# A three-layer decoder block: the triangular inverse of the first layer stays in two halves, and the off-diagonal block is applied to values

## The edit

The corner of the inverse is not formed. `half_y`, the copy of its result into `y_full`, and the tile `x64` with the transpose (`below_32`) and the GpSimd copies that filled it are gone. `u` of a chunk is now made in two steps. `u_halves` multiplies the two diagonal 64x64 blocks of the inverse with the two halves of `v`, on rows 0 to 63 and 64 to 127; ScalarE copies the upper half of the result to `u`. `u_lower` multiplies `z3` by that upper half and adds it to the lower half in the same PSUM bank, and ScalarE copies the lower half. The order on TensorE after it:

```diff
-                half_y(b)
+                u_halves(b, par, 0)
                 if behind:
                     project_out(pb, 0, 1)
-                u_first(b, par)
+                u_lower(b, 0)
                 if behind:
                     project_out(pb, 1, 0, keys)
                 state(b, par)
...
-                u_second(b, par)
+                u_halves(b, par, 1)
                 output_first(b, par)
+                u_lower(b, 1)
                 if ahead > 1:
                     project_k(mb_, par, 0, 1, (sgs, b))
                 output_second(b, par)
```

TensorE's new functions in place of `half_y`, `u_first` and `u_second`:

```diff
+            def u_halves(b, par, c):
+
+                if c == 0:
+                    after(pe, merge_cp, b, CP_Y2 + 1)
+                    after(pe, y_diags, b)
+                    after(pe, vc, b, 2)
+                else:
+                    after(pe, w1d, b)
                 stand_alone(pe)
...
                 for hh in range(H1):
                     o = slice(hh * P, (hh + 1) * P)
-                    last = pe.matmul(bank[4][:, o], y_full[:, hh, :], v[:, par, 0, o], start=True, stop=True)
+                    for rows, more in ((slice(0, HALF), False), (slice(HALF, P), True)):
+                        last = pe.matmul(bank[4][rows, o], y_full[rows, c * H1 + hh, rows], v[rows, par, c, o], 
+                                         start=hh == 0 or not more, stop=not more)
                 last.then_inc(tail.sem, 1)
...
+            def u_lower(b, c):
+
+                if c == 0:
+                    after(pe, merge_cp, b, CP_Z3)
+                after(pe, us, b, 2 * c + 1)
+                stand_alone(pe)
+                for hh in range(H1):
+                    o = slice(hh * P, (hh + 1) * P)
+                    last = pe.matmul(bank[4][HALF:P, o], z3[:, c * H1 + hh, :], u[0:HALF, c, o], start=False, stop=hh == H1 - 1)
+                last.then_inc(tail.sem, 1)
```

ScalarE, VectorE and GpSimd:

```diff
-            def copy_u(b, k, out, src):
-                after(act, tail, b, k)
-                if k == 1:
+            def copy_u(b, c, low):
+                after(act, tail, b, (U_LOW if low else U_HALVES)[c])
+                if c == 0 and not low:
                     after(act, tail, b, back=1)
-                act.activation(out, src, ACT.Copy).then_inc(us.sem, 1)
+                rows = slice(HALF, P) if low else slice(0, HALF)
+                act.activation(u[rows, c, :], bank[4][rows, :], ACT.Copy).then_inc(us.sem, 1)
...
-                copy_merge(b, HALF_Y, y_full[0:HALF, :, HALF:P], part(6, slice(0, HALF), HALF))
-                copy_u(b, 1, u[:, 0, :], bank[4][:, :])
-                copy_u(b, 4, u[:, 1, :], bank[4][:, :])
+                copy_u(b, 0, False)
+                copy_u(b, 0, True)
+                copy_u(b, 1, False)
+                copy_u(b, 1, True)
                 out_square(b, 0)
...
-            def below_32(b):
-                after(dve, merge_cp, b, CP_Y2)
-                after(dve, merge_mm, b, HALF_Y, 1)
-                dve.transpose(x64[quad(1), :, quad(0)], y_full[quad(0), :, quad(1)]).then_inc(blocks.sem, 1)
...
-                after(pool, blocks, b, IS_X32)
-                after(pool, merge_mm, b, HALF_Y, 1)
-                for q in range(2):
-                    after(pool, x_diags, b, q)
-                    stand_alone(pool)
-                    pool.tensor_copy(x64[quad(q), :, quad(q)], x32[quad(q), :, :]).then_inc(x_diags.sem, 1)
-                after(pool, x_diags, b)
```

More of the change, by code:

```diff
@@ L149, in delta_layer @@
         y_full = sb("y_full", [P, NC * H1, P])
-        x64 = sb("x64", [HALF, NC * H1, HALF])
         z3 = sb("z3", [HALF, NC * H1, HALF])
@@ L173, in delta_layer @@
         gp = sig("gp", 2 * NC)
-        merge_mm = sig("merge_mm", 10)
-        XE, XE_T, XEX, XEX_T, QUAD_Z, QUAD_Y, HALF_Z, HALF_Y = 1, 2, 3, 4, 5, 7, 9, 10
-        tail = sig("tail", 6)
+        merge_mm = sig("merge_mm", 9)
+        XE, XE_T, XEX, XEX_T, QUAD_Z, QUAD_Y, HALF_Z = 1, 2, 3, 4, 5, 7, 9
+        tail = sig("tail", 8)
+        U_HALVES, U_LOW, STATE, KEY_STATE, OUTPUT = (1, 5), (2, 7), 3, 4, (6, 8)
         at_tr = sig("at_tr", NC)
@@ L188, in delta_layer @@
         x16s = sig("x16s", 1)
-        merge_cp = sig("merge_cp", 9)
-        CP_Z1, CP_Z1T, CP_D1, CP_Z2, CP_Y2, CP_Z3, CP_Y3 = 1, 2, 3, 4, 6, 8, 9
-        us = sig("us", NC)
+        merge_cp = sig("merge_cp", 8)
+        CP_Z1, CP_Z1T, CP_D1, CP_Z2, CP_Y2, CP_Z3 = 1, 2, 3, 4, 6, 8
+        us = sig("us", 2 * NC)
         osqs = sig("osqs", NC)
@@ L199, in delta_layer @@
         subst = sig("subst", 2 * SB)
-        blocks = sig("blocks", 4)
-        IS_Y16, IS_Y32, IS_X32, IS_X21 = 1, 2, 3, 4
+        blocks = sig("blocks", 3)
+        IS_Y16, IS_Y32, IS_X32 = 1, 2, 3
         s_s = sig("s", 1)
@@ L213, in delta_layer @@
         y_diags = sig("y_diags", QUADS)
-        x_diags = sig("x_diags", 2)
         rrs = sig("rrs", 2 * NC)
@@ L462, in half_z @@
                 last.then_inc(merge_mm.sem, 1)
[L464 to L467, removed]
-                stand_alone(pe)
[L469 to L476, removed]
+            def u_halves(b, par, c):
[5 more added lines that the diff above has]
+                    after(pe, w1d, b)
+                stand_alone(pe)
                 for hh in range(H1):
                     o = slice(hh * P, (hh + 1) * P)
-                    last = pe.matmul(bank[4][:, o], y_full[:, hh, :], v[:, par, 0, o], start=True, stop=True)
+                    for rows, more in ((slice(0, HALF), False), (slice(HALF, P), True)):
[10 more added lines that the diff above has]
+                    last = pe.matmul(bank[4][HALF:P, o], z3[:, c * H1 + hh, :], u[0:HALF, c, o], start=False, stop=hh == H1 - 1)
                 last.then_inc(tail.sem, 1)
             def state(b, par):
-                after(pe, us, b, 1)
+                after(pe, us, b, 2)
                 for pr in range(PAIRS):
@@ L496, in key_state @@
                 last.then_inc(tail.sem, 1)
[L498 to L503, removed]
             def output_first(b, par):
@@ L513, in output_second @@
             def output_second(b, par):
-                after(pe, us, b, 2)
+                after(pe, us, b)
                 for pr in range(PAIRS):
@@ L565, in step @@
                 whole, first, rest = range(KT), range(KT // 2), range(KT // 2, KT)
-                project_v(b, par, 0, 0, whole, (us, b, NC, 1))
+                project_v(b, par, 0, 0, whole, (us, b, 2 * NC, 1))
                 if ahead:
@@ L701, in part @@
                 return bank[bk][rows, 0:NC * H1 * n].rearrange("p (g n) -> p g n", n=n)
-            def copy_u(b, k, out, src):
-                after(act, tail, b, k)
-                if k == 1:
+            def copy_u(b, c, low):
+                after(act, tail, b, (U_LOW if low else U_HALVES)[c])
+                if c == 0 and not low:
                     after(act, tail, b, back=1)
-                act.activation(out, src, ACT.Copy).then_inc(us.sem, 1)
+                rows = slice(HALF, P) if low else slice(0, HALF)
+                act.activation(u[rows, c, :], bank[4][rows, :], ACT.Copy).then_inc(us.sem, 1)
             def out_square(b, c):
-                after(act, tail, b, 5 + c)
+                after(act, tail, b, OUTPUT[c])
                 after(act, at_tr, b, c + 1, 1)
@@ L743, in _ @@
             copy_gram(b0, 0, 1)
-            act.wait_ge(zeros, 4)
+            act.wait_ge(zeros, 3)
             below_16(b0, 0)
@@ L774, in step @@
                 copy_v(b, par, 1)
-                after(act, tail, b, 4, 1)
+                after(act, tail, b, U_HALVES[1], 1)
                 copy_merge(b, QUAD_Y, y_full[quad(0), :, quad(1)], part(5, quad(0), W), -1.0)
@@ L782, in step @@
                 gate_silu(b, par, 1)
+                after(act, tail, b, U_LOW[1], 1)
                 copy_merge(b, HALF_Z, z3[:, :, :], part(5, slice(0, HALF), HALF), -1.0)
@@ L869, in blocks_32 @@
                 after(dve, blocks, b, IS_Y32)
-                after(dve, x_diags, b, back=1)
+                after(dve, merge_mm, b, QUAD_Y + 1, 1)
                 dve.transpose(x32[:, :, :], y32[:, :, :]).then_inc(blocks.sem, 1)
-            def below_32(b):
-                after(dve, merge_cp, b, CP_Y2)
-                after(dve, merge_mm, b, HALF_Y, 1)
-                dve.transpose(x64[quad(1), :, quad(0)], y_full[quad(0), :, quad(1)]).then_inc(blocks.sem, 1)
             def copy_state(b):
-                after(dve, tail, b, 2)
-                after(dve, tail, b, 6, 1)
+                after(dve, tail, b, STATE)
+                after(dve, tail, b, back=1)
                 dve.tensor_tensor(s[:, :].rearrange("p (g n) -> p g n", g=PAIRS), bank[5][:, :].rearrange("p (g n) -> p g n", g=PAIRS),
@@ L884, in rest_of_v @@
             def rest_of_v(b, par):
-                after(dve, tail, b, 3)
+                after(dve, tail, b, KEY_STATE)
                 after(dve, vc, b, 2)
@@ L978, in step @@
                     att_low(pb, 0)
-                below_32(b)
                 if behind:
```

(8 more changed lines are left out.)

## The program it belongs to

```python
def step(S, xs):
    qc, kc, vc, bc = xs
    kb = kc * bc[:, None]
    A = jnp.tril(kb @ kc.T, -1)
    U = solve_triangular(eye + A, vc * bc[:, None] - kb @ S, lower=True)
    o = qc @ S + jnp.tril(qc @ kc.T) @ U
    return (S + kc.T @ U, o)
```

## Where the time went without the edit

| what | value |
|---|---|
| time, median of 3 runs | 1855.16 us (1855.08 to 1858.58) |
| the profiled execution's own time | 1858.83 us |
| span of its profile | 1857.0 us |
| TensorE (PE) busy | 1714.7 us, 92% of the span |
| VectorE (DVE) busy | 1108.4 us, 60% |
| ScalarE (ACT) busy | 651.2 us, 35% |
| GpSimd (POOL) busy | 405.4 us, 22% |
| mean granted TensorE clock | 0.965 of full speed |

### Profiler output for the unedited kernel

The page is one execution under the profiler, slowest core; times in us unless marked ns, Lnnn a source line. Parts: engine busy times, 40 slices in busy tenths (PEclk is TensorE's granted clock), DMA queues, the critical chain, the costliest instruction groups (busy, mean ns, idle before and its releaser), DMA issues. The chain is left out here.

```text
span 1857.0 us, 35942 instructions
## 1 busy us (share of the span) xinstructions
PE 1714.7 (92%) x12392; PEld 1340.4 (72%) x12392; DVE 1108.4 (60%) x2217; ACT 651.2 (35%) x1353; POOL 405.4 (22%) x618
## 2 busy tenths in 40 slices
PE   3699999999999975899999999999869999999998
PEld 2588778888788755677778777777556777777775
DVE  4677777777877644577777778777634223332333
ACT  4344455444454323333543444344232111111110
POOL 2234333334333222121221222122200000000000
PEclk7899999999999987899999999999879999999999
DMA  4102112112111115444635453554071011101100
GB/s 156 21 19 64 45 41 54 40 41 66 40 42 43 30 37 174 102 119 118 150 98 131 120 137 101 126 134 106 13 245 45 1 45 45 45 0 45 46 23 23
DMA packets 164442, 136.08 MB, mean 73 GB/s; under 512 B 64576, under 2 KB 134400, under 8 KB 164352
## 3 DMA queue, kind: packets, MB, share of 16 engines
q1 hardware_dynamic: 164352, 135.02, 26.7%
HBM read 56.78 MB, written 27.33 MB: 45 GB/s over the span
## 5 line engine op out<-in xcount | busy, mean ns | idle before, releaser
L2010 DVE TENSOR_SCALAR f_hq<-f_bank,f_b 128x512 fp8e4<-128x512 f32 x64 | 48.0, 751 | 279.5 <-PE f_bank L94 279.5
L92 PE MATMUL f_bank<-f_xt_hi,f_w 128*128 128x512 f32 x512 | 203.6, 398 | 1.5 <-DVE f_xt_lo L2001 1.5
L93 PE MATMUL f_bank<-f_xt_lo,f_w 128*128 128x512 f32 x512 | 203.7, 398 | 0.0
L94 PE MATMUL f_bank<-f_xt_hi,f_w 128*128 128x512 f32 x512 | 203.2, 397 | 0.0
L1629 DVE TENSOR_REDUCE c_mx<-c_bank 128x2 f32<-128x512 f32 x256 | 165.6, 686 | 36.4 <-PE c_bank L1379 35.1
L1964 ACT ACTIVATE f_hq<-f_bank,f_b 128x512 fp8e4<-128x512 f32 x64 | 44.0, 687 | 359.8 <-PE f_bank L94 359.8
L1544 ACT ACTIVATE c_pt<-c_bank 128x512 f32<-128x512 f32 x256 | 132.2, 613 | 90.7 <-PE c_bank L1396 90.7
L1644 DVE RECIPROCAL c_rec<-c_bank 128x256 f32<-128x256 f32 x64 | 112.5, 1758 | 54.3 <-PE c_bank L1412 52.7
L92 PEld LDWEIGHTS f_bank<-f_xt_hi,f_w 128*128 128x128 f32 x512 | 96.6, 189 | 26.4 <-issue 1.9
L1924 PE MATMUL f_bank<-f_w,f_hq 128*128 128x512 fp8e4 x512 | 113.0, 379 | 1.1 <-DVE f_w L2053 1.1
L93 PEld LDWEIGHTS f_bank<-f_xt_lo,f_w 128*128 128x128 f32 x512 | 96.7, 189 | 23.6
(11 more groups left out here) (222 smaller groups left out, 4191.7 us busy)
## 6 DMA issues: line engine op xcount, KB each, us to landing
c_kst<-c_k_hi SPq DMA_DIRECT2D x128, 128.0 KB, 2.3
c_qst<-c_q_hi SPq DMA_DIRECT2D x128, 128.0 KB, 3.4
d_xt<-in_xt SPq DMA_DIRECT2D x16, 518.0 KB, 3.8
d_xn<-in_x SPq DMA_DIRECT2D x16, 512.0 KB, 3.8
x_scratch<-d_x SPq DMA_DIRECT2D x16, 512.0 KB
c_xr<-x_scratch SPq DMA_DIRECT2D x16, 512.0 KB, 5.6
c_kst<-c_k_lo SPq DMA_DIRECT2D x64, 128.0 KB, 2.3
c_qst<-c_q_lo SPq DMA_DIRECT2D x64, 128.0 KB, 3.4
```

Source lines behind the costliest of these rows:

```text
L92: pe.matmul(out, lhi, rhi, start=first, stop=False)
L93: pe.matmul(out, lhi, rlo, start=False, stop=False)
L94: return pe.matmul(out, llo, rhi, start=False, stop=last)
L2010: dve.tensor_scalar(hq[:, m, :], bank[m % 4][:, :], b1[:, m:m + 1], 0.0, ALU.add, ALU.max, saturate=False)\
```

## Measured

The kernel now needs 1.7% more time.

The kernel after took 1888.41 us (median; 1887.32 to 1889.32), the kernel before 1855.78 us beside it: a ratio of 1.0173, 95% interval 1.0155 to 1.019. So it is slower by 32.6 us, about 2.0 us for each of the 16 batches. The forecast was 1868 us, in a range that ended at 1880.

The account below looks back on a forecast made before the run. TensorE's time in the first layer was taken as the bound: -1.07 + 0.2 + 1.78 + 0.1 = +1.0 us a batch, +16 us in 16 batches, with -5 and +2 together +13 us: 1868 us, range 1858 to 1880.

Parts of the forecast that it names:

- What bounds the kernel, and the direction: First layer: TensorE time added or taken counts, 16 times over; +1.0 us a batch; slower 0.78.
- The two halves overlap, 0.95 to 1.05 us a chunk: Full u product cut into two halves: 16 instructions of 128 columns, overlapping on separate parts of the array.
- The +0.1 us each: Extra TensorE time for each chunk's u product in halves, over 0.89 us for the full block; +0.2 us a batch.
- The lower product, 0.89 us: Added on TensorE twice a batch: 8 instructions at 111 ns, nothing beside them; +1.78 us a batch.
- the 0.1 allowed: Wait of the second lower product for the copy of u's upper half: +0.1 us a batch.
- Waits behind the merge shrink, -5 us: Some waits behind the merge shrink by what TensorE is late: perhaps -5 us in all.
- The last two batches, +2 us for a round trip that no projection hides: The last two batches have no projections to hide the extra round trip through ScalarE: +2 us.
- The removal of the corner's product, -1.07 us a batch: TensorE no longer runs the corner's product in each batch: -1.07 us; engines freed elsewhere do not set the pace.
- The other side, 1837 us: All small products overlap at 36 ns: halves 0.58, lower product 0.29 us, a batch loses 1.1 us; faster had chance 0.11.

Follow-up runs that it names:

- the run with the wait of 2.11: The kernel before with the first chunk's output square on ScalarE delayed until the next but one batch's query projection is done: 1885.28 us, against 1865.58 us before.

## Looking back

### Why the prediction was right in direction and wrong in size

The change makes the kernel slower by 32.6 us (1855.78 to 1888.41 us), because TensorE is what the first layer runs on, and the two lower products cost it more than the corner's product that they replace. In each batch the new products take 2.04 us (halves) and 2.03 us (lower), the old ones 1.07 us (corner) and 1.71 us (full `u`), so 1.29 us more, or 20.6 us in 16 batches. The switch between 64x64 products and others adds 0.36 us a batch (5.8 us): 0.25 at the pieces of projections and 0.11 at the first chunk's output product. The remaining 0.34 us (5.4 us) is waiting: 0.17 for the copy of `u`'s upper half, and 0.17 that TensorE's idle time grew.

The prediction added up to +13 us, 19.6 us too little. The products, and the wait for the copy between them, were priced too low by 0.81 us a batch (13 us). Another 0.48 us (7.7 us) is idle time that was to shrink and grew; against these stand 2 us that were set down for the last two batches and did not come. The second copy of `u` on ScalarE pushes the square of the first chunk's output back, and VectorE stands still for up to 1.9 us a batch. Moving that square one place up gave back 13.5 us (1874.91 us). In twelve batches TensorE's idle time fell by 6.4 us, where the change had added 2.0, so most of this is a gain that the change could have had, more than a part of its loss.

- **What bounds the kernel, and the direction: right.** With four lower products a chunk added to the kernel before, and no new wait or copy, it went from 1856.8 to 1893.4 us. Time on TensorE is paid nearly in full.
- **The two halves overlap, 0.95 to 1.05 us a chunk: right.** 16 instructions take 1.02 us in the trace of after (the two of a pair start 6 to 7 ns apart, the pairs 0.11 us), and with the two halves put into the kernel before and nothing else changed in its order the loss was 9.2 us; one after the other they would have been about twice as long. The +0.1 us each was counted from 0.89 us, the dearer of the two full products; the other took 0.81. The Trainium skill, in "TensorE: Matmul & The Clock Gate", section "Part 3: Packing small matmuls — row/col tiling", says that matmuls on different tiles of the array run concurrently; this trace agrees, 16 instructions of 128 columns in 1.02 us on two tiles against 8 in 1.01 us on one.
- **The lower product, 0.89 us: too small, it takes 1.01.** The price per instruction (111 ns) was read off a group of 128x128 products between others of the same shape, and inside the new group it holds: the starts are 0.11 us apart. But the first instruction takes 0.16 us and the last 0.20 us to the next start. A group of 64x64 products pays at its ends, and so do its neighbours. The weight loads show how; the first line is the second chunk's full `u` product before, the others are the first chunk's lower product, the output product and the second chunk's lower product after:

```profile
332.22 0.98 PEld L502 LDWEIGHTS d_bank<-d_v,d_y_full 128*128 128x128 f32 x8
```

```profile
337.02 0.84 PEld L487 LDWEIGHTS d_bank<-d_u,d_z 64*64 64x64 f32 x8 [0.37 <-issue]
345.22 0.97 PEld L511 LDWEIGHTS d_bank<-d_u,d_pt 128*128 128x128 f32 x8 [0.17 <-issue]
346.31 0.84 PEld L487 LDWEIGHTS d_bank<-d_u,d_z 64*64 64x64 f32 x8
```

  Before, the loads start 0.12 us ahead of their products (332.22 against 332.34), under the product in front; at the start of a 64x64 group and right behind one they start with them, at 337.02, 345.22 and 346.31. The last of these coincides with a wait for ScalarE, but at 337.02 no copy was waited for. With only the two halves put into the kernel before, where no copy is waited for there, the output product took 0.92 us instead of 0.81. The misses are 0.25 us a batch for the two lower products, 0.13 for the halves, 0.18 at the output product (0.28 us against the 0.1 allowed; 0.17 of it is the wait for the copy), and 0.25 at the projections' pieces, for which nothing was allowed.
- **Waits behind the merge shrink, -5 us: failed, and the largest single miss.** TensorE's idle time grew, from 0.77 to 0.94 us a batch, where 0.46 was counted on. The wait for one copy in the merge did shrink (`d_d`, 5.98 to 4.16 us in twelve batches), but the wait for the keys grew by more (1.39 to 5.99 us). The reason is ScalarE's program order. The square of the first chunk's output needs nothing of the lower product, but it stood behind the copy of the lower half, which does. VectorE waited 23.4 us for it in 500 us, and with it came late what VectorE does next, the keys that TensorE waits for among it. With the square put ahead of that copy, the wait for the keys fell to 1.86 us and idle time to 0.41 us a batch, so 0.36 us below before, or 5.8 us in 16 batches: the gain of the prediction was there to be had, but the order of the copies ate it.
- **The last two batches, +2 us for a round trip that no projection hides: not seen.** From the first product of the last but one batch to the last product of the layer the trace of before takes 88.1 us and that of after 89.3 us, so two batches lost 1.2 us together, less than two batches of the middle.
- **The removal of the corner's product, -1.07 us a batch: right in the trace of after, but not a gain by itself.** Left out of the kernel before with nothing in its place, it gave only 11.0 us, 0.7 us a batch. Where the other 0.4 us went is not shown: idle time was higher in that kernel's trace (1.61 us a batch), but there is no trace of the kernel before from the same chip.
- **The other side, 1837 us, if the lower product overlapped too: it does not.** Its eight instructions lie on one quarter of the array with nothing beside them and take 126 ns each in the mean.

Whether the late square is a cost of its own was tried in the kernel before: delayed there with no product changed, it cost 12 to 23 us. That shows that lateness alone costs time, but not how much of the loss it makes here: TensorE was idle for 2.27 us a batch in that kernel, and for 0.94 in the one after. That the longer work of the kernel after hides more of the delay would fit, but is not shown. The parts do not add up to the loss one by one, as each alone meets other waits: 36.6 for the lower products, 9.2 for the halves, -11.0 for the corner and 13.5 for the square make 48 us, not 32.6. The account of TensorE's timeline does: 1.29 + 0.28 + 0.25 + 0.17 = 1.99 us a batch, of the 2.0 measured.

### What to carry to other kernels

On an engine that is never free, replacing a small product inside a factor by a product with the values is judged by instructions and columns, by what they have beside them on the array and by the edges of the group: eight 64x64 instructions on one quarter cost as much here as sixteen on two, and each new 64x64 group cost the product ahead of it about 0.1 us. When a step is cut in two on an engine that works in order, look at what stands behind its second half in that queue, and move ahead what doesn't need it; here moving one line was worth 13.5 us. A gain from waits that shrink should only be counted when the chain that ends them has been followed through the other engines' new order.

### What the runs showed of the hardware

- A group of 64x64 products between 128x128 ones costs more than its instructions. A group of eight 128x128 products behind it took 0.1 us more (0.81 to 0.92 us for the output product, 0.81 to 0.92 and 0.90 to 1.00 us for the `u` products behind an added lower product), and the projection product ahead of it 0.09 us more (0.23 to 0.32 us with 512 columns, 0.12 to 0.21 us with 260).
- An evicting copy of 64 partitions and 512 columns takes as long as one of 128 (0.59 against 0.60 us), so a copy cut in two by rows costs double.
- TensorE's granted clock was 0.50 of full speed (1.2 GHz) for about 3 us behind a wait of 2.11 us, 0.50 over a stretch of 6.30 us behind one of 3.68 us, and 0.55 in the mean over one of 6.70 us behind one of 2.82 us; behind the wait of 2.11 us the row of a product of 512 columns is 0.63 us long instead of 0.39. Behind a wait of 1.36 us in the last batch, and behind one of 2.15 us in the run with the wait of 2.11, it stayed at 1.00.
